# Four-layer residual kernel: the order of the turns and the Gelu on ScalarE and VectorE, one wait of GpSimd and one DMA semaphore

### What does this kernel compute?

```python
x = x + _L0_cond_ref(x, zX, zY, zR, 1, 1)       # 5-point Laplacian in x and y, and zR * y * (1 - y)
x = x + _L1_cond_ref(x, ids1, down_w, down_b, up_w, up_b, ln_g, ln_b)
x = x + _L2_cond_ref(x, ids2, W1, b1, W2, b2, gamma, beta)
x = x + _L3_cond_ref(x, s_init, alphas, W1, b1, g1, be1, W2, b2, g2, be2, Wt, bt, gt, bet, 4)

# L1 and L2: a bottleneck of 128 with weights picked by the layer's id
z = relu(hidden @ Wd[id] + bd[id])
y = hidden + z @ Wu[id] + bu[id]
return layernorm(y) * g[id] + b[id]

# L3: 512 -> 2048 -> 512, then a recurrence over the layers
h = _ln(gelu(z @ W1 + b1), g1, be1)
phi = _ln(h @ W2 + b2, g2, be2)
for l in range(16):
    s = (1 - a[l]) * s + a[l] * phi[l]
    if (l + 1) % 4 == 0:
        s = _ln(gelu(concatenate([s, ckpt]) @ Wt + bt), gt, bet)
    s_list.append(s)
```

### What was edited?

ScalarE now takes block g's Gelu group (Gelu, high half, square) ahead of the high halves of slot g's turns. VectorE makes the low half of a slot's turns one slot later, and the sync engine issues their transposes one slot later with it. GpSimd's sum XG no longer waits until VectorE has read the PSUM bank of the tile before. The bottleneck's bias column `dnb` has a semaphore of its own for each of its two places, where it shared one with the row loads.

```diff
 def ubr_loads(w):
-    rows = min(w + 1, 2 * SEEDED_UP)
-    return 16 * (3 * rows + 2 * (w + 1 - rows))
+    return 16 * (w + 1 + min(w + 1, 2 * SEEDED_UP))
...
+        dnb_ld = [sem("dnb_ld0"), sem("dnb_ld1")]
...
# sync engine, load_up
                 sp.dma_start(dnb[:, w % 2:w % 2 + 1], dn_b[w % 2][bass.ds(i, 1)].rearrange("a p -> p a"))\
-                    .then_inc(ubr_ld, 16)
+                    .then_inc(dnb_ld[w % 2], 16)
...
# sync engine, loop over slots
                 if 0 <= g - 1 < NQ:
                     turn_hidden(g - 1)
-                for e in SLOT[g]:
+                for e in SLOT.get(g - 1, ()):
                     if e[0] == "T":
                         event(e)
...
# GpSimd, event XG
                     wait_vec(pool, 2 * m + y_)
-                    if m > 0 and j > 0:
-                        pool.wait_ge(yf_done, UP[y_, m, j - 1] + 1)
...
-                for kinds in (("XG",), ("T",), ("SA", "PA", "PB", "MN", "MB"), ("U",), ("LP", "UD")):
+                for kinds in (("XG",), ("SA", "PA", "PB", "MN", "MB"), ("U",), ("LP", "UD")):
...
# ScalarE, event D
-                    act.wait_ge(ubr_ld, ubr_loads(w))
+                    act.wait_ge(dnb_ld[w % 2], 16 * (w // 2 + 1))
...
# ScalarE, loop over slots (halve is early, renamed)
                     seed(g + 1)
-                for e in SLOT[g]:
-                    early(e)
                 if 0 <= g < NQ:
                     hidden(g)
+                for e in SLOT[g]:
+                    halve(e)
                 for e in SLOT[g]:
                     event(e)
...
# VectorE, loop over slots
                 for e in SLOT.get(g - 1, ()):
                     bottleneck(e)
-                for e in SLOT[g]:
+                for e in SLOT.get(g - 1, ()):
                     turn(e)
```

More of the change, by code:

```diff
@@ L842, in turn, with halve @@
                 copy(hl[:, i % 2, 0], turn_src(t, m, j), thi_done)
-            def early(e):
+            def halve(e):
                 if e[0] == "T":
```

### What does the profiler show before the change?

One profiled execution on the slowest core, in us unless ns is written; L12 is line 12 of the kernel. 1 busy time (PEld: TensorE's weight loads), 2 busy tenths in 40 slices (PEclk: granted clock), 3 DMA queues, 4 the chain that ended last, 5 costly groups with the idle time before them and its releaser, 6 DMA issues. The chain is left out here.

```text
span 1818.1 us, 25804 instructions
## 1 busy us (share of the span) xinstructions
PE 1664.0 (92%) x7522; PEld 739.9 (41%) x7522; DVE 1294.1 (71%) x2017; ACT 933.5 (51%) x2079; POOL 854.6 (47%) x1087
## 2 busy tenths in 40 slices
PE   3779899888999999999899998999899999999997
PEld 1334344333344434444344443434344443444443
DVE  7897778677776867687666876868677686777533
ACT  4544444565554555555555555556555465555441
POOL 2434546454544646355443654636454464544212
PEclk9989999999999999999999999999999999999999
DMA  8164565876555465655556455565656456565422
GB/s 301 47 139 93 99 137 112 181 138 146 104 107 120 111 151 110 152 117 107 127 102 150 111 123 112 113 153 116 151 104 131 91 116 151 110 127 110 87 55 52
DMA packets 555268, 221.23 MB, mean 122 GB/s; under 512 B 503490, under 2 KB 520162, under 8 KB 552440
## 3 DMA queue, kind: packets, MB, share of 16 engines
q1 hardware_dynamic: 552576, 212.24, 54.9%
q10 hardware_dynamic: 2552, 7.34, 1.0%
HBM read 80.04 MB, written 16.78 MB: 53 GB/s over the span
## 5 line engine op out<-in xcount | busy, mean ns | idle before, releaser
L1133 PE MATMUL hp<-w1s,x3t 128*128 128x512 f16 x3072 | 717.1, 384 | 33.1 <-ACT hp L712 33.1
L1148 PE MATMUL phi<-w2s,late 128*128 128x512 f16 x3072 | 712.7, 382 | 5.1 <-DVE w2s L874 5.1
L1133 PEld LDWEIGHTS hp<-w1s,x3t 128*128 128x128 f16 x3072 | 302.3, 99 | 408.1 <-issue 55.8
L585 POOL TENSOR_TENSOR tiny<-tiny 128x1 f32<-128x1 f32 x544 | 260.7, 481 | 417.8 <-DVE tiny L878 279.8
L1148 PEld LDWEIGHTS phi<-w2s,late 128*128 128x128 f16 x3072 | 302.4, 99 | 375.2 <-issue 18.4
L874 DVE SCALAR_TENSOR_TENSOR late<-hp,late 128x512 f16<-128x512 f32 x256 | 174.8, 683 | 165.5 <-ACT late L726 165.5
L720 ACT ACTIVATE hp<-hp 128x512 f32<-128x512 f32 x256 | 148.7, 581 | 203.9 <-PE hp L1133 203.0
L712 ACT ACTIVATE hl<-xr 128x512 f16<-128x512 f32 x120 | 75.3, 628 | 335.0 <-DVE xr L874 324.2
L712 ACT ACTIVATE late<-hp 128x512 f16<-128x512 f32 x256 | 152.8, 597 | 142.2 <-DMA late<-late 135.9
L874 DVE SCALAR_TENSOR_TENSOR xr<-y,tiny,xr 128x512 f32<-128x512 f32 x128 | 142.4, 1113 | 92.7 <-issue 90.7
L585 POOL TENSOR_TENSOR xr<-x,vec 128x512 f32<-128x512 f32 x64 | 87.2, 1363 | 214.4 <-DVE y L874 195.6
(11 more groups left out here) (140 smaller groups left out, 1673.6 us busy)
## 6 DMA issues: line engine op xcount, KB each, us to landing
xin<-in_x SPq DMA_DIRECT2D x16, 1024.0 KB
out<-xr SPq DMA_DIRECT2D x48, 256.0 KB, 3.1
wraw<-in_L_cond_W SPq DMA_DIRECT2D x32, 256.0 KB, 3.2
xin<-in_x SPq DMA_DIRECT2D x32, 252.0 KB
wraw<-in_L_cond_down_w SPq DMA_DIRECT2D x16, 256.0 KB, 2.8
wraw<-in_L_cond_up_w SPq DMA_DIRECT2D x16, 256.0 KB, 3.3
vec<-in_L_cond_ln_g SPq DMA_DIRECT2D x16, 256.0 KB, 3.8
vec<-in_L_cond_ln_b SPq DMA_DIRECT2D x16, 256.0 KB, 5.1
```

Of the source, the lines that this page charges most:

```text
L585: pool.tensor_tensor(out_, a, b, op).then_inc(done, 1)
L1133: last = pe.matmul(h, x3t[:, u, k, j * P:(j + 1) * P], w1s[:, v, k, cols], start=False, stop=(k == NT - 1 and u == 1), skip_group_check=is ...
L1148: last = pe.matmul(phi[:, n % 2], ht[:, q % 4, u, k], w2s[:, v, NT * fc + k], start=(fc == 0 and k == 0 and t == 0), stop=(fc == FB - 1 an ...
```

### How long did it take before?

| | before |
|---|---|
| time, median of 2 runs | 1821.65 us (1821.28 to 1822.02) |
| time of the profiled execution | 1819.83 us |
| its span | 1818.1 us |
| TensorE busy (matmuls) | 1664.0 us, 92%, 7522 matmuls |
| VectorE busy | 1294.1 us, 71% |
| ScalarE busy | 933.5 us, 51% |
| GpSimd busy | 854.6 us, 47% |
| mean granted TensorE clock | 0.974 |

### What did the forecast say?

The prediction took TensorE to bound the kernel and summed 1821.65 - 35 + 13 + 5 to about 1804 us, 8 times in 10 between 1776 and 1834 us.

### Did it help?

The kernel now needs 3.8% more time.

The changed kernel took 1890.12 us (1887.05 to 1893.19, 2 runs) against 1821.65 us: a ratio of 1.0376, 95% interval 1.0303 to 1.0449. It is slower by 68.5 us.

A forecast was written before the change was run, and what follows sets the result against it.

The forecast's parts named there:

- The bound: Whole kernel: TensorE bounds it, busy 1664 of 1818 us, with 81.6 us of named waits from 300 to 1750 us.
- The gain: TensorE's waits for seeds and zs: Gelu ahead of the turn and GpSimd's freed small operations take 35 us off 57.9 us.
- the part that was booked as a cost: Low halves and transposes issued behind the next block's low half, 2 to 4 us later; 13 us added to the sum.
- The failed step: TensorE's wait for transposes into ft, ahead of bottleneck products: was to grow from 23.7 us to about 37 us.
- The way to the other side: Nearly all about 30 bottleneck products wait 2 us longer, 60 us against 20 gained: about 1860 us; 0.06 slower by over 2%.
- The first layers: First two layers, where some last turn stands one slot ahead of its product: 5 us added.
- the rivals: Follow-up theories, no chances given: high half behind the Gelu makes turns late; GpSimd's early sums slow VectorE's operations.

### Why was the prediction wrong?

The forecast was 1804 us, a small gain; the kernel took 1890.12 us, 3.8% more than before.

**Main cause.** The turns (high half on ScalarE, low half on VectorE, transpose by DMA) reach TensorE too late for the products of the two bottlenecks. The last transpose was issued 6.2 us ahead of the second bottleneck's product before and 1.1 us ahead after, 3.5 and 1.1 us for the first, while it takes 3.0 us or more to land. TensorE's wait for them from 300 us on went from 23.7 to 93.9 us. With only the slot of delay put into the kernel before (low halves and their transposes one slot later, nothing else changed), it took 1955.5 us, 133 us more. The kernel before with nothing but GpSimd's wait taken away took 1779.76 us. So the rest of the change, the slot of delay and the Gelu order (and the bias column's semaphores, which were not timed apart), cost 110 us from there (1890.12 less 1779.76 us), and GpSimd's part hid 40 us of it. Either of the two is enough for most of the loss: without the slot of delay the changed kernel still took 1876.0 us, without the Gelu order 1906.65 us.

**A good part of the lateness was made in the sync engine's queue.** The sync engine issues its DMAs in a fixed order, so a transpose whose data is ready waits for what stands ahead of it there. One slot of delay put the second bottleneck's last turn behind the reloads of its own slot, which it had stood ahead of. In one layer the low half was done at 836.57 us and the transpose was issued at 840.61 us, after four reloads and one hidden block's transpose. With those reloads moved a slot later, behind the transpose, and nothing else, the kernel took 1848.28 us, 42 us less, and the wait before that product fell from 3.0 to 0.2 us a layer. What is left of the delay lies with the first bottleneck, whose product still waited 3.9 us a layer. Its last transpose had stood 3.3 us in the queue before and stood 2.4 us there after, so the queue did not grow; it was issued later all the same, 1.1 us ahead instead of 3.5, and landed in 5.3 us instead of 4.2, now behind seven loads of xin that it had stood ahead of. How much the low half's slot and how much these loads cost there is open: no run moved the loads.

**The bound was right.** TensorE was named as what bounds the kernel, and the time between the spans lies in its waits and its busy time: 51.9 us more of waits and 21.1 us more busy.

**The gain was right in size, and partly by luck.** 35 us were to come off TensorE's 57.9 us of waits for seeds and for zs (the halves of a bottleneck's z, which its second matmul needs), and 29.2 us did: 57.9 us became 28.7 us. But it was put down to the Gelu order above all. Of the 29.2 us, 16.5 us were the wait for zs. Past 300 us that wait was also gone with only the slot of delay put into the kernel before, and it was still 12.1 us with only the slot of delay taken out of the changed kernel: it went with the part that was booked as a cost. With the late turns in place the Gelu order was worth 16.5 us by the medians, not clear of the noise, while taking GpSimd's wait away was worth 55 us there and 40 us in the kernel before. There GpSimd's small operations no longer stood behind its sum, and VectorE's idle time ahead of its product into xr fell from 92.7 to 20.9 us.

**The failed step is TensorE's wait for the transposes into ft.** It was to grow from 23.7 to about 37 us and grew to 93.9 us. The delay had been taken as VectorE's alone, 2 to 4 us, and as a delay that most products had room for. In one layer, around 801 us before and 833 us after, the transpose came 7.94 us after its xr was begun, where it had been 2.16 us: 5.8 us of delay, 1.8 us of it until the low half was done and 4.04 us in a queue that the forecast had not looked at. The room was 6.2 us ahead against 3.0 us of landing for the second product, and none for the first: 3.5 us ahead against 4.2 us. The way to the other side that was named, nearly every product waiting some 2 us longer, 60 us in all, was the right one, with 1860 us and little chance: per layer the two products waited 2.4 and 3.0 us longer. A second cost of the delay was not in the sum at all. ScalarE writes a turn's high half only when one of two places has been freed by an earlier transpose; with only the slot of delay put into the kernel before, it waited 323.8 us for that instead of 67.0 us, and TensorE's wait for seeds of hidden banks rose from 33.1 to 82.8 us.

**The first layers** were to cost 5 us more; TensorE's waits in the first 300 us grew by 10.9 us.

**The clock was not in the sum.** The same 7522 matmuls were busy 1685.1 us, not 1664.0 us, and the mean granted clock fell from 0.974 to 0.957: a wait is followed by a stretch that is partly at 1.2 GHz. In the changed kernel, behind two waits, of 2.93 us for a seed and 5.20 us for ft with 12 matmuls between them, the 26 matmuls from 908.0 to 914.8 us kept TensorE busy for 6.80 us at a mean granted clock of 0.76; a little later 28 of them took 5.80 us at 1.00. The 348 matmuls of the bottleneck products, most of the waits for ft just ahead of them, took 500 ns each instead of 408 ns, 26.9 us in all. The 21.1 us of busy time are nearly a third of the 73.3 us between the spans.

**Why the rivals fall.** GpSimd working beside VectorE does lengthen VectorE's operations: the product into xr went from 1113 to 1344 ns, and back to 1112 ns with GpSimd's wait put back. But it was 1341 ns in the kernel that took 1779.76 us, so this is no cause of the loss. The high half behind the Gelu isn't the cause as long as the low half comes a slot later: with the high halves put back first the kernel took 1906.65 us. It is one without the slot of delay: with low half and transpose in their old slot, and Gelu and GpSimd as changed, the kernel took 1876.0 us against 1779.76 us without the new Gelu order, as VectorE then waits for the high half (6.20 us in one case) ahead of the weights' low half that the product needs. The two reorderings of the change belong together: without GpSimd's wait, the Gelu order alone costs 96 us, the slot of delay alone 127 us and both together 110 us (the semaphores are in all three), and in each case something that TensorE needs is late.

The Gelu order alone in the kernel before, and the semaphore of the bias column alone, were not run.

### What carries over to other kernels?

When work moves by one slot, go through the queue of every engine that hands it on, the one that issues the DMAs first: what did it stand ahead of, and what does it stand behind now? Here an order of four small reloads and one transpose was worth 42 us. Count the room of a transfer from its issue to the consumer, less the time that this transfer takes to land, for each consumer by itself: the median was 3.0 us, but the transposes that the first product waited for took 4.2 us, and had no room. And take a change of several parts apart before forecasting it: one part here was worth 40 us of gain by itself.

### What did the runs show of the hardware?

An operation of VectorE with two inputs in SBUF took about twice as long where GpSimd worked at its side. In the changed kernel one low half took 0.68 us at 833.33 us, with GpSimd idle, and the next 1.37 us at 835.20 us, beside GpSimd's sum that had begun at 834.75 us. The Trainium skill, page "SBUF — State Buffer", section "SBUF: two separate sides", says that such an operation and one of GpSimd that reads SBUF contend for one pair of ports, held for a whole instruction. The trace agrees in kind: GpSimd's sum ended at 836.02 us and the low half 0.55 us later, at 836.57 us, as if most of it had run after the sum.

The transposes can't simply be given to a second issuing engine to be out of the reloads' way: the Trainium skill, page "DMA: Bandwidth & Descriptors", section "DMA Transpose (X-bar)", says that two streams of transposes in flight at once can silently corrupt each other, unless the later one waits until the earlier one has completed. No run here tried it; the gain above came from order within one queue.
